# Attention: turning the split output with transposing DMAs instead of TensorE transposes and VectorE copies

### Which function is being tuned?

```python
h = _L0_tok_ref(x, L0_tok_weight, L0_tok_weight_scale)
h = h + _L0_attn_ref(_layernorm(h, axis=-1), L0_attn_W_qkv, L0_attn_W_out, L0_attn_b_out)
h = h + _L0_ffn_ref(_layernorm(h, axis=-1), ...)

def _L0_attn_ref(x, W_qkv, W_out, b_out):
    ...
    dist = _l2_dist(Q)
    attn = jax.nn.softmax(-dist * scale, axis=-1)
    out = jnp.einsum('bhnm,bhmd->bhnd', attn, V)
    out = out.transpose(0, 2, 1, 3).reshape(B, N, E)
    return out @ W_out.T + b_out
```

### Which lines change?

`pack` is turned into `chunks` by two DMAs with transpose, one for each tile of 128 tokens (128 x 384 fp16 in, three blocks of 128 x 128 out). SyncE issues them in the same step as before, behind the eight loads of the next sequence, once GpSimd has split the output and the projection before has read `chunks`. The six TensorE transposes, the PSUM places that they used and the two copies of VectorE are gone. The projection waits for the DMAs, and so does GpSimd before it writes `pack` again.

```diff
--- before.py
+++ after.py
@@ -535,11 +535,10 @@
         t_ps = m.bank("t_ps")[:].rearrange("p (h n) -> p h n", n=P)
         o_ps = m.ps("o_ps", [P, 4, SEQ], F32)
         x_ps = m.ps("x_ps", [P, STEPS, 512], F32)
-        c_ps = [o_ps[:, 3, 0:P].bitcast(F16), o_ps[:, 3, P:SEQ].bitcast(F16), x_ps[:, 0, W:512].bitcast(F16)]
         (dist_mm, clamped, rooted, exped, turned, e10_done, pv_done, o_done, ot_done, recip_done, att_done,
-         hi_done, lo_done, xt_done, chunks_done, wo_done, h1_done, hb_done) = (m.sem(x) for x in (
+         hi_done, lo_done, chunks_in, wo_done, h1_done, hb_done) = (m.sem(x) for x in (
              "dist_mm", "clamped", "rooted", "exped", "turned", "e10_done", "pv_done", "o_done", "ot_done",
-             "recip_done", "att_done", "hi_done", "lo_done", "xt_done", "chunks_done", "wo_done", "h1_done", "hb_done"))
+             "recip_done", "att_done", "hi_done", "lo_done", "chunks_in", "wo_done", "h1_done", "hb_done"))
         (stat_done, aggr_done, var_done, rstd_done, xn_done, xhi_done, xlo_done) = (
             m.sem(x) for x in ("stat", "aggr", "var", "rstd", "xn", "xhi", "xlo"))
         padded, halved, set_up = m.sem("padded"), m.sem("halved"), m.sems("set_up", 2)
@@ -574,7 +573,7 @@
             def split_out(t):
                 if t.live(NB):
                     pool.wait_ge(att_done, t.times(1, 1))
-                    need(pool, xt_done, t.times(1, 0))
+                    need(pool, chunks_in, t.times(16 * STEPS))
                     nc.gpsimd.tensor_copy(pack[:, :, 0:D], att[:]).then_inc(hi_done, 1)
                     pool.wait_ge(hi_done, t.times(1, 1))
                     nc.gpsimd.tensor_tensor(pack[:, :, D:2 * P], att[:, :, P:D], pack[:, :, P:D], ALU.subtract)
@@ -640,6 +639,12 @@
                 t = i.back(-1)
                 if t.live(NB):
                     load(t)
+                t = i.back(post)
+                if t.live(NB):
+                    sp.wait_ge(lo_done, t.times(1, 1))
+                    need(sp, wo_done, t.times(1, 0))
+                    for s in range(STEPS):
+                        sp.dma_start_transpose(out=chunks[:, :, s * P:(s + 1) * P], in_=pack[:, s, :]).then_inc(chunks_in, 16)
                 t = i.back(lag - 1)
                 if t.live(NB):
                     a = t.slot(2)
@@ -737,19 +742,9 @@
                             last = pe.transpose(x_ps[:, s, g * P:(g + 1) * P], o_sb[:, g, s * P:(s + 1) * P], k["eye32"][:])
                     last.then_inc(ot_done, 1)
 
-            def turn_pack(r):
-                if r.live(NB):
-                    pe.wait_ge(lo_done, r.times(1, 1))
-                    need(pe, chunks_done, r.times(2, 0))
-                    need(pe, o_done, min(r.c + 2, NB))
-                    for s in range(STEPS):
-                        for c in range(3):
-                            last = pe.transpose(c_ps[c][:, s * P:(s + 1) * P], pack[:, s, c * P:(c + 1) * P], k["eye16"][:])
-                    last.then_inc(xt_done, 1)
-
             def project(r):
                 if r.live(NB):
-                    pe.wait_ge(chunks_done, r.times(2, 2))
+                    pe.wait_ge(chunks_in, r.times(16 * STEPS, 16 * STEPS))
                     pe.wait_ge(att_done, r.times(1, 1))
                     for s in range(STEPS):
                         for c, (w, x) in enumerate(CHUNKS):
@@ -763,7 +758,6 @@
                 fill(i, 1)
                 turn(v, 0)
                 fill(i, 2)
-                turn_pack(p)
                 fill(i, 3)
                 turn(v, 1)
                 values(v, 0)
@@ -816,14 +810,6 @@
                     nc.vector.tensor_tensor(att[:].rearrange("p s (h d) -> p s h d", d=HD), heads[:, :, :, 0:HD],
                                             recip[:, :, :, None].to_broadcast([P, STEPS, HEADS, HD]),
                                             ALU.mult).then_inc(att_done, 1)
-
-            def keep_chunks(r):
-                if r.live(NB):
-                    dve.wait_ge(xt_done, r.times(1, 1))
-                    need(dve, wo_done, r.times(1, 0))
-                    nc.vector.tensor_copy(chunks[:, 0:2], o_ps[:, 3].bitcast(F16).rearrange("p (c n) -> p c n", n=SEQ)
-                                          ).then_inc(chunks_done, 1)
-                    nc.vector.tensor_copy(chunks[:, 2], c_ps[2]).then_inc(chunks_done, 1)
 
             def add_rows(r):
                 if r.live(NB):
@@ -853,7 +839,6 @@
                 clamp(i, 1)
                 keep_turned(v, 0)
                 clamp(i, 2)
-                keep_chunks(p)
                 clamp(i, 3)
                 keep_turned(v, 1)
                 clamp(i, 4)
```

### Where does the old version spend its time?

How to read it: one execution, slowest core, us unless ns; L and a number is a source line. 1 busy time by engine, 2 the same in 40 slices (tenths; PEclk the granted TensorE clock), 3 DMA queues, 4 the chain that set the end, 5 groups by cost and what they waited for, 6 DMA issues and landing times. The chain is left out here.

```text
span 2703.4 us, 70466 instructions
## 1 busy us (share of the span) xinstructions
PE 2454.0 (91%) x28184; PEld 2013.1 (74%) x28184; DVE 1964.5 (73%) x4255; ACT 1519.3 (56%) x1979; POOL 1422.1 (53%) x1604
## 2 busy tenths in 40 slices
PE   4999599999999868999947999999999999999997
PEld 4777266666666557888836888888888888888886
DVE  7998799999999745777745666566666666666653
ACT  5877599999999913333323444444444444444443
POOL 6886157777777750111103555555555555555553
PEclk9999599999999979999968999999999999999998
DMA  5776567766776345233223343324343433343322
GB/s 156 222 216 197 123 148 163 162 168 163 162 168 162 110 153 157 81 86 86 80 82 88 76 83 76 81 46 82 77 81 77 82 77 64 63 79 80 46 49 24
DMA packets 244199, 295.62 MB, mean 109 GB/s; under 512 B 44320, under 2 KB 216736, under 8 KB 243872
## 3 DMA queue, kind: packets, MB, share of 16 engines
q1 hardware_dynamic: 188576, 221.86, 30.7%
q0 software_dynamic: 55296, 69.25, 15.1%
HBM read 185.61 MB, written 105.38 MB: 108 GB/s over the span
## 5 line engine op out<-in xcount | busy, mean ns | idle before, releaser
L958 PE MATMUL experts_gu_ps<-experts_chunks,experts_wgu 128*128 128x256 f16 x6144 | 704.8, 273 | 2.5 <-DVE experts_h L1010 1.5
L958 PEld LDWEIGHTS experts_gu_ps<-experts_chunks,experts_wgu 128*128 128x128 f16 x6144 | 600.0, 98 | 73.0 <-DVE experts_h L1010 1.8
L1593 POOL DMA_INDIRECT out<-experts_y,experts_ids x256 | 417.1, 1629 | 446.3 <-DVE experts_y L1693 387.8
L996 ACT ACTIVATE experts_silu<-experts_gu_ps 128x512 f32<-128x512 f32 x384 | 208.6, 595 | 628.9 <-PE experts_gu_ps L963 628.9
L1010 DVE SCALAR_TENSOR_TENSOR experts_h<-experts_gu_ps,experts_silu 128x512 f32<-128x512 f32 x384 | 251.1, 686 | 390.0 <-PE experts_gu_ps L963 304.3
L979 PE MATMUL experts_y_ps<-experts_wd,experts_h_hi 128*128 128x192 f16 x3072 | 396.3, 246 | 0.8 <-DVE experts_h_lo L1017 0.8
L800 DVE TENSOR_SCALAR att_dist<-att_d_ps 128x512 f32<-128x512 f32 x576 | 377.1, 680 | 22.8 <-PE att_d_ps L695 11.7
L979 PE MATMUL experts_y_ps<-experts_wd,experts_h_lo 128*128 128x192 f16 x1536 | 377.9, 246 | 0.0
L1580 POOL DMA_INDIRECT experts_rows<-packs,experts_ids x256 | 273.4, 1068 | 149.9 <-issue 59.4
L1017 DVE TENSOR_TENSOR experts_h_lo<-experts_h,experts_h_hi 128x512 f16<-128x512 f32 x384 | 265.6, 692 | 69.9 <-ACT experts_h_hi L1003 39.9
L979 PEld LDWEIGHTS experts_y_ps<-experts_wd,experts_h_hi 128*128 128x128 f16 x3072 | 270.5, 98 | 13.3 <-issue 10.6
(11 more groups left out here) (215 smaller groups left out, 4721.7 us busy)
## 6 DMA issues: line engine op xcount, KB each, us to landing
att_moving<-stack SPq DMA_DIRECT2D x128, 192.0 KB
att_fixed<-stack SPq DMA_DIRECT2D x256, 96.0 KB
packs<-att_xpack SPq DMA_DIRECT2D x64, 224.0 KB, 3.0
gates_pack<-packs SPq DMA_DIRECT2D x32, 448.0 KB, 4.7
values<-emb_vals SPq DMA_DIRECT2D x64, 204.0 KB
att_vals<-values SPq DMA_DIRECT2D x64, 204.0 KB
h<-emb_h SPq DMA_DIRECT2D x64, 192.0 KB
stack<-emb_q_parts SPq DMA_DIRECT2D x64, 192.0 KB
```

The lines of the kernel that those rows point to most:

```text
L958: pe.matmul(self.gu_ps[v][:, half, j, :], w[v][j][:, s, cols], chunks[v][:, x, tokens], start=j == 0 and c == 0, stop=False, skip_group_ch ...
L996: self.nc.scalar.activation(self.silu[:, u % 2], self.gu_ps[u % 2][:, :, 0, :], ACT.Silu, scale=1.0 / SPLIT).then_inc(self.silu_done, 1)
L1593: nc.gpsimd.indirect_dma_start(out=out_dram, in_=y[:, a, s, :], in_offset=None, compute_op=ALU.add, out_offset=bass.IndirectOffsetOnAxis(a ...
```

### How long did it take before?

| | |
|---|---|
| time, median of 3 runs | 2710.37 us (2704.72 to 2713.51) |
| the profiled execution, its own time | 2705.08 us |
| its span | 2703.4 us |
| mean granted TensorE clock | 0.967 of full speed |
| TensorE busy | 2454.0 us (91%) |
| VectorE busy | 1964.5 us (73%) |
| ScalarE busy | 1519.3 us (56%) |
| GpSimd busy | 1422.1 us (53%) |
| copies of `chunks` out of PSUM (lines 824, 826), median of each | 415 ns, 281 ns, 64 of each |

### What did the forecast say?

VectorE was taken as the bound, busy 97.42 us of 100. Steps of 14.2 us in place of 10.14 cost 55 x 4.1 = 225 us, nine draining steps 27: 2710 + 252 = 2962 us, range 2800 to 3190.

### Did it help?

Slower: a run takes 9.7% more time than it did.

The changed kernel takes 2971.88 us (2966.99 to 2977.03, 4 runs) against 2710.72 us for the kernel before (4 runs): a ratio of 1.0967, 95% interval 1.0938 to 1.0996. It is 261 us slower.

A forecast was written before the change was run, and what follows sets the result against it.

The forecast's parts named there:

- The claim on what bounded the kernel before: In the attention stage VectorE bounds the kernel, busy 97.42 us of 100, with TensorE at 90.58.
- The loop, as forecast: SyncE's next loads wait for the step's last distance matmuls, closing a loop; the step becomes 8.7 us + T, 14.2 us.
- 3.2 us of load issues: On SyncE, the next sequence's eight loads are issued from 705.13 to 708.29 us, before the transposes can be issued.
- T: Time from the transposes' issue on SyncE to their landing, which the projection awaits: 5.5 us, with only 1.4 us free.
- 5.55 us for the rest: Time on TensorE from the projection's start, 709.70 us, to the end of the step's last distance matmuls, 715.25.
- 27 us for the nine last steps: Loss in the nine draining steps of the attention loop, without loads: about 3 us each, 27 us.
- 2.5 us of queueing behind the loads: Part of T: the transposes share the loads' queue and lie behind most of their bytes, estimated at 2.5 us.
- 3 us for the two transposes: Part of T: two serial transposing DMAs of 96 KB each take about 3 us.
- the gain of at most 45 us: If nothing else moved, VectorE's two removed copies would give back at most 64 x 0.70 = 45 us.
- the fast case of 2666 us: Transposes overtake the loads, landing in about 1.4 us; VectorE stays the bound, 0.7 us less per step; chance of faster 0.06.
- the long upper side: Upper range to 3190 us, because a crossbar handling the blocks one at a time could make T 9 us.

### Why the forecast of 2962 us came near, and which of its steps did not hold

The kernel was forecast to slow from 2710 to 2962 us, within 2800 to 3190; it measured 2971.88 us. The direction and the place of the loss were right. That the number came so near is in part luck: the landing of the DMAs was put too high by 1.1 us per step, and a slower TensorE clock that takes as much was not in the sum. The claim on what bounded the kernel before was wrong.

**The main cause is a wait in TensorE's program order; with the clock that falls behind it, it accounts for nearly the whole loss.** One step of the attention loop handles one sequence of 256 tokens. The projection, whose operand the DMAs now bring, stands in the middle of TensorE's step, with four of the nine groups of distance matmuls (fills) behind it. TensorE stands there until both DMAs land, so VectorE gets no new distances to clamp for up to 5.3 us, and SyncE issues its next loads only when the fills are done: the wait is on the loop of every step. With the same DMAs issued in the same place, but the projection taken one step later from a second buffer, the kernel took 2711.72 us, 1.0015 of the kernel before (1.0004 to 1.0025), and the step was back at 10.15 us with landings of 4.2 us that nobody waited for.

**The loop, as forecast: issues, landing, rest of the step.** The forecast added 3.2 us of load issues, T = 5.5 us from the transposes' issue to their landing and 5.55 us for the rest, 14.2 us for a step of 10.14, times 55, and 27 us for the nine last steps, which load nothing. Measured over 30 steps in the middle of the stage: 3.57, 4.42 and 6.72, a step of 14.72 us against 10.15. The steps ahead of them were shorter. From projection to projection the 54 steps that load took 238 us more than before, 4.4 each, where the forecast had 4.1; the last nine took 15 us more, 1.65 each, where it had 3. That is 253 of the 263.5 us between the two profiled executions.

**T was over-sized, by 1.1 us.** It was put together from 2.5 us of queueing behind the loads and 3 us for the two transposes. In one of the last steps, with no loads ahead, the transposes issued at 1208.19 us were in for the projection at 1211.90: 3.7 us for the pair by itself, two issues of 1.24 us and the last landing 2.4 us after its issue. So the pair was under-sized by 0.7 us and the queueing was far too high. Behind the loads T was 3.84 us in the mean of the first 22 sequences, 0.1 us above that, and 4.94 us in the next 25. The second level is not shown to be queueing behind the loads either: with the transposes issued ahead of the loads T was 4.07 and 5.14 us for the same two groups of sequences. What sets it stays open.

**The clock was left out, and cost 1.14 us per step.** The forecast kept the 5.55 us from the projection to the step's end as they were. After a wait of 2.8 us before the projection TensorE's granted clock over the next 8.00 us was 0.63, and the projection took 1.78 us in place of 1.00; after a wait of 2.98 us in the step before, the clock stayed full and the rest took 5.59 us. Of the 30 steps, 8 had the full clock and took 5.58 to 5.59 us here as before, and 22 had 0.63 to 0.79 and took 6.78 to 8.00 us. The mean of the rest was 6.72 against 5.58 us: by an estimate from these 30 steps, 55 x 1.14 = 63 us of the loss is what the lower clock takes behind the wait. The longer way to the projection, 7.99 us from the step's start in place of 4.57, takes about three times as much.

**VectorE was not what bounded the step.** Its 97.42 us busy in 100 was read as the bound, with 0.70 us of copies per step, up to 45 us in all, to be gained. With the copies, the six TensorE transposes and the DMAs all left out the kernel took 2707.0 us, 0.9995 of before (0.9982 to 1.0008), and the step stayed at 10.15 us while VectorE fell to 92.90 us busy. The two copies are therefore not what sets the step. By the idle times the path alternates: VectorE's clamps and its copy of the turned tile release TensorE, then TensorE's run of turns and products releases VectorE's next clamp. VectorE's copies lay beside TensorE's part of it and TensorE's transposes beside VectorE's, so both only filled waits. That nothing else bounds the step was not tried separately. The two sentences of the forecast that rest on it, the gain of at most 45 us and the fast case of 2666 us, had no ground: had the DMAs been free, the time would have been that of the kernel before, as this kernel and the one with the projection one step later (2711.72 us) show.

**That the crossbar might work block by block and stretch T to 9 us** was the reason for the long upper side. The runs do not show that: with plain DMAs of the same bytes the kernel took 2964.07 us (one run), T was 4.23 us in place of 4.42, and SyncE's issue got shorter. The Trainium skill says in "Advanced Engine Details and Errata", section "X-Bar Transpose (TRN2)": "TRN2 transpose DMAs are as fast as regular DMAs". In this kernel the landings agree with that (medians of 3.5 and 3.6 us), the issues do not (1.245 and 0.60 us).

**The order in the queue is about half of it.** With the transposes issued ahead of the eight loads the kernel took 2852.32 us, 1.0529 of before (1.0505 to 1.0553): 120 us less than with the loads ahead. T did not get shorter by it (4.82 us in the mean over 480 to 925 us, against 4.42); SyncE issues the transposes sooner, 7.50 us behind the projection before in place of 9.35, at full clock in both. Part of what is left is the landing itself: in its steps near 500 us T was still 3.8 us, and the step 11.3. From about 660 us on T was about 5 us, and the projection and what follows it often ran at the lower clock.

The Trainium skill, "VectorE: DVE Perf Modes", section "The three transpose paths", puts one 128x128 bf16 transpose at 390 ns on TensorE and 1309 ns through the DMA crossbar. The traces have 219 ns in the median for one of the fp16 TensorE transposes taken out, at full clock, and 3.7 us from the first issue for the six blocks that came as a pair of DMAs: what this loop waits for is the landing of the pair.

### What carries over to other kernels?

Before moving work from an engine to a DMA, find the instruction that reads the result and count how far behind the issue it stands in its engine's order: here 1.3 us were there (from the transposes' issue to the projection where nothing waits, with the projection one step later) and 4.4 were needed, and everything behind that instruction waited too. The same DMA one pipeline step ahead of its reader, with a second buffer, cost 0.15% in this kernel. And an engine busy for 97 us in 100 need not be the bound: look at both engines' short waits around the work that is to go, and ask whether its removal would let the next instruction of the other engine start earlier.

### What did the runs show of the hardware that was not expected?

- An issue of a transposing DMA of 128 x 384 fp16 holds SyncE for 1.245 us in the median and up to 2.5 us; a plain one of the same bytes 0.60 us. In these two kernels both land 2.4 to 2.5 us after their issue at the least, 3.5 and 3.6 us in the median.
- A DMA share of 0.94 in place of 0.70, with 53,244 packets added over the stage (297,443 in place of 244,199 in the whole execution), did not move a step of 10.15 us by 0.1 us as long as no engine waited for the added DMAs.
- Idle stretches of about 3 us before the same instruction were followed by a full clock in one step and by a granted clock of 0.63 over the next 8 us in another, which costs up to 2.4 us (8.00 against 5.59) of a step.
- The time from the transposes' issue to the projection rises by about 1.1 us with the 23rd sequence and falls back with the 48th, in the changed kernel and in that with the transposes first, at 673.6 and 608.9 us of the span; with plain DMAs it rises with the same one, by 0.9 us. No run shows the cause.
